# Preparing the next layer's feed-forward weights inside a pass, and copying its vectors on ScalarE in every pass

## What was changed

`between` is gone. The second pass of each layer (p = 1, 9, ... 41) is a pass of its own in the programs of SyncE, GpSimd, VectorE and ScalarE, called `turn`. In it SyncE loads W1 ahead of its first unit's windows and W2 behind them, ScalarE copies `w1h` in the third unit, and GpSimd makes `w1l` at the end of the fourth. `vec` is copied by ScalarE, not by VectorE, at the end of every pass. TensorE's program is the same.

```diff
-def passes(eng, body, between=None, ending=None):
+def passes(eng, body, turn=None, ending=None):
-    for t in range(2):
-        body(t)
-    if between is None and ending is None:
+    body(0)
+    if turn is None:
+        body(1)
         with eng.Fori(2, PASSES) as t:
             body(t)
...
     else:
+        turn(1)
         with eng.Fori(0, LAYERS - 1) as l:
-            between(l)
-            with eng.Fori(0, LPASS) as g:
+            with eng.Fori(0, LPASS - 1) as g:
                 body(l * LPASS + (g + 2))
-        between(LAYERS - 1)
...
+            turn(l * LPASS + (LPASS + 1))
...
 # SyncE
+            def next_w2(p):
+                if not isinstance(p, int):
+                    l = p >> 3
+                    sp.wait_ge(f_x, l * LPASS + (FCREDIT - LPASS))
+                    sp.sem_inc(sp_go, 1)
+                    sp.wait_ge(ld_w2, l * 48)
+                    sp.sem_inc(sp_go, 1)
+                    load_w2(bound(l, LAYERS - 1), bound(l & 1, 1))
+            def next_w1(p):
+                if not isinstance(p, int):
+                    sp.wait_ge(w1_split, p >> 3)
+                    sp.sem_inc(sp_go, 1)
+                    load_w1(bound(p >> 3, LAYERS - 1))
...
-            def between(l):
-                if not isinstance(l, int):
-                    sp.wait_ge(w1_split, l + 1)
-                    sp.sem_inc(sp_go, 1)
-                    load_w1(l + 1)
...
 # GpSimd
             def first_half(ff, at):
                 pool.wait_ge(u_y, nu(at))
+                pool.sem_inc(pool_go, 1)
                 pool.tensor_copy(lnz[:, 0:PAIR, 0:64], x[:, at_batch(ff.batch, PAIR), 0:64]).then_inc(f_z0, 1)
...
                     if k == 3 and live_ff(p, 1):
                         rsqrt_of(Ff(p, 1).n + LN_FF)
-            def between(l):
-                pool.wait_ge(w1_hi, l + 1)
-                pool.tensor_tensor(w1l[:, :], w1st[:, :], w1h[:, :].bitcast(F32), ALU.subtract).then_inc(w1_split, 1)
+                    if k == 3 and turn:
+                        split_w1(p)
...
 # VectorE
-            def between(l):
-                dve.tensor_copy(vec[:, :].unsqueeze(1), vec_all[:, at_batch(l, 1), :]).then_inc(vec_done, 1)
-                dve.wait_ge(vec_done, l + 1)
-                dve.sem_inc(dve_go, 1)
...
 # ScalarE
             def take_xfT(ff):
                 act.wait_ge(f_T, ff.n)
+                act.wait_ge(vec_done, ff.n)
...
+            def split_w1(p):
+                act.wait_ge(ld_w1, (p >> 3) * 16 + 16)
+                if not isinstance(p, int):
+                    act.wait_ge(f_ab, (p - 2) * FB + FB)
+                act.activation(w1h[:, :], w1st[:, :], ACT.Copy).then_inc(w1_hi, 1)
+            def layer_vectors(ff, p):
+                if live_ff(p, 2):
+                    act.wait_ge(f_h, Ff(p, 2).n * FB)
+                act.activation(vec[:, :].unsqueeze(1), vec_all[:, at_batch(ff.layer, 1), :], ACT.Copy).then_inc(vec_done, 1)
...
                     if k == 2 and live(p, k, 0):
                         split_wq(p + LPASS, bound(((p >> 3) + 1) & 1, 1), bound(p % LPASS, LPASS - 1))
+                    if k == 2 and turn:
+                        split_w1(p)
+                    if k == 3 and live_ff(p, 1):
+                        layer_vectors(Ff(p, 1), p)
...
-            def between(l):
-                act.wait_ge(vec_done, l + 1)
-                act.wait_ge(ld_w1, l * 16 + 16)
-                act.activation(w1h[:, :], w1st[:, :], ACT.Copy).then_inc(w1_hi, 1)
```

More of the change, by code:

```diff
@@ L130, in __init__ @@
         self.layers = ((t - back) >> 3) + 1
+        self.layer = bound((t - back) >> 3, LAYERS - 1)
         self.slot = bound(((t - back) >> 3) & 1, 1)
@@ L139, in live_ff @@
     return not isinstance(t, int) or 0 <= t - back < PASSES
-def passes(eng, body, between=None, ending=None):
-    for t in range(2):
-        body(t)
-    if between is None and ending is None:
+def passes(eng, body, turn=None, ending=None):
+    body(0)
+    if turn is None:
+        body(1)
         with eng.Fori(2, PASSES) as t:
             body(t)
-    elif between is None:
-        with eng.Fori(2, PASSES - LPASS + 2) as t:
-            body(t)
     else:
+        turn(1)
         with eng.Fori(0, LAYERS - 1) as l:
-            between(l)
-            with eng.Fori(0, LPASS) as g:
+            with eng.Fori(0, LPASS - 1) as g:
                 body(l * LPASS + (g + 2))
-        between(LAYERS - 1)
-    body = body if ending is None else ending
-    if between is not None or ending is not None:
+            turn(l * LPASS + (LPASS + 1))
+        body = body if ending is None else ending
         with eng.Fori(0, LPASS - 2) as g:
@@ L411, in build @@
         pe_go = sem("pe_go")
+        pool_go = sem("pool_go")
         sp_go = sem("sp_go")
@@ L600, in next_weights, with body @@
                 load_wq(bound(p + (LPASS + 1), LPASS * (LAYERS + 1)))
-            def body(p, ending=False):
+            def next_w2(p):
[11 more added lines that the diff above has]
+                    load_w1(bound(p >> 3, LAYERS - 1))
+            def body(p, turn=False, ending=False):
                 for k in range(UPER):
                     at = Unit(p, k)
+                    if turn and k == 0:
+                        next_w1(p)
                     if live(p, k, 0):
@@ L616, in body @@
                         store(Ff(p, 2))
-            def between(l):
-                if not isinstance(l, int):
-                    sp.wait_ge(w1_split, l + 1)
-                    sp.sem_inc(sp_go, 1)
-                    load_w1(l + 1)
[L623 to L627, removed]
+                    if k == 0 and turn:
+                        next_w2(p)
             for b in range(2):
@@ L638, in store, with turn @@
                 sp.dma_start(ov[:, at_batch(ff.batch, PAIR), :], ybuf[:, at_batch(ff.batch, PAIR), :]).then_inc(st_out, 16)
+            def turn(p):
+                body(p, turn=True)
             def ending(p):
-                body(p, True)
+                body(p, ending=True)
             ov = out.rearrange("b p d -> p b d")
-            passes(sp, body, between, ending)
+            passes(sp, body, turn, ending)
             sp.wait_ge(ld_wq, 16 * (LPASS + 1 + PASSES))
@@ L753, in first_half @@
                 pool.wait_ge(u_y, nu(at))
+                pool.sem_inc(pool_go, 1)
                 pool.tensor_copy(lnz[:, 0:PAIR, 0:64], x[:, at_batch(ff.batch, PAIR), 0:64]).then_inc(f_z0, 1)
+            def split_w1(p):
+                pool.wait_ge(w1_hi, (p >> 3) + 1)
+                pool.tensor_tensor(w1l[:, :], w1st[:, :], w1h[:, :].bitcast(F32), ALU.subtract).then_inc(w1_split, 1)
             def split_xf(ff):
@@ L795, in _, with turn @@
             xT_low(1, 2)
+            def turn(p):
+                body(p, turn=True)
             def ending(p):
-                body(p, True)
-            passes(pool, body, between, ending)
+                body(p, ending=True)
+            passes(pool, body, turn, ending)
         @block.vector
@@ L1171, in body, with turn @@
                         last_apply(Ff(p, 2))
-            def between(l):
-                dve.tensor_copy(vec[:, :].unsqueeze(1), vec_all[:, at_batch(l, 1), :]).then_inc(vec_done, 1)
-                dve.wait_ge(vec_done, l + 1)
-                dve.sem_inc(dve_go, 1)
+            def turn(p):
+                body(p, turn=True)
             def ending(p):
-                body(p, True)
+                body(p, ending=True)
             dve.wait_ge(kept, GROUPS)
-            passes(dve, body, between, ending)
+            passes(dve, body, turn, ending)
             dve.wait_ge(f_x, FCREDIT + PASSES)
@@ L1398, in gelu, with split_w1, body @@
                                bias=b1g[0:cn, j:j + 1]).then_inc(f_gel, 1)
-            def body(p):
+            def split_w1(p):
+                act.wait_ge(ld_w1, (p >> 3) * 16 + 16)
[6 more added lines that the diff above has]
+                act.activation(vec[:, :].unsqueeze(1), vec_all[:, at_batch(ff.layer, 1), :], ACT.Copy).then_inc(vec_done, 1)
+            def body(p, turn=False):
                 for k in range(UPER):
@@ L1451, in _, with turn @@
                 take_xT3(b, (PT3, QKB[1])[b][:, 0:P], b + 1)
-            passes(act, body, between)
+            def turn(p):
+                body(p, turn=True)
+            passes(act, body, turn)
         @block.tensor
```

## What the kernel has to compute

```python
def ffn_layer(x, g, bln, W1, b1, W2, b2):
    mu = x.mean(-1, keepdims=True)
    var = ((x - mu) ** 2).mean(-1, keepdims=True)
    xn = (x - mu) / jnp.sqrt(var + 1e-05) * g + bln
    hg = xn @ W1 + b1
    a, gate = jnp.split(hg, 2, -1)
    return a * jax.nn.gelu(gate, approximate=False) @ W2 + b2
...
for i in range(DEPTH):                       # DEPTH = 6
    x = attn_layer(shift_tokens(x), Wqkv[i], q_scale[i], k_scale[i], Wo[i]) + x
    x = ffn_layer(shift_tokens(x), ln_g[i], ln_b[i], W1[i], b1[i], W2[i], b2[i]) + x
```

## Where the time went without the edit

| | before |
|---|---|
| time, median of 3 (lowest to highest) | 2062.14 us (2061.8 to 2063.75) |
| profiled execution, its own time | 2060.89 us |
| its span | 2058.7 us |
| TensorE matmul busy | 1888.3 us, 92% |
| VectorE busy | 1565.0 us, 76% |
| ScalarE busy | 1444.8 us, 70% |
| GpSimd busy | 1169.2 us, 57% |
| chain that ended last | PE 61%, DVE 16%, issue 12%, ACT 3% |

### Its profile

The page is one execution under the profiler, slowest core; times in us unless marked ns, Lnnn a source line. Parts: engine busy times, 40 slices in busy tenths (PEclk is TensorE's granted clock), DMA queues, the critical chain, the costliest instruction groups (busy, mean ns, idle before and its releaser), DMA issues.

```text
span 2058.7 us, 94810 instructions
## 1 busy us (share of the span) xinstructions
PE 1888.3 (92%) x35512; PEld 1552.7 (75%) x35512; DVE 1565.0 (76%) x3109; ACT 1444.8 (70%) x3337; POOL 1169.2 (57%) x1212
## 2 busy tenths in 40 slices
PE   4599999368999999999999999999999999999995
PEld 3488888346788878788788878788887878877774
DVE  4544444666888888888888888888888888888884
ACT  1255555355787878887787888788787878877773
POOL 1011111365666676766667676766767676676762
PEclk9799999779999999999999999999999999999998
DMA  4000000023232232223232322323233322323231
GB/s 129 4 6 5 5 3 4 20 55 76 67 76 67 73 78 71 72 67 76 68 81 68 74 72 68 81 69 75 66 74 78 73 71 68 75 65 77 68 75 35
DMA packets 178597, 125.43 MB, mean 61 GB/s; under 512 B 67477, under 2 KB 177278, under 8 KB 178302
## 3 DMA queue, kind: packets, MB, share of 16 engines
q1 hardware_dynamic: 178558, 124.93, 24.5%
HBM read 24.66 MB, written 1.05 MB: 12 GB/s over the span
## 4 chain that ended last, share of the span: by engine, by line
PE 61%; DVE 16%; issue 12%; ACT 3%; POOL 1%; DVEq 1%; DMA 0%; ACTq 0%; POOLq 0%; SPq 0%
PE psum L1661 7%; PE psum L1663 6%; PE psum L1749 6%; PE psum L1662 6%; DVE rt L1016 5%; PE psum L1686 5%; PE psum L1732 4%; PE psum L1708 4%; PE psum L1740 4%; PE psum L1780 4%; DVE lnx L1093 3%; PE psum L1612 3%; PE psum L1619 2%; DVE ssq L1024 2%; PE psum L1719 2%
## 5 line engine op out<-in xcount | busy, mean ns | idle before, releaser
L732 POOL TENSOR_TENSOR ra<-rt 128x512 f32<-128x512 f32 x384 | 492.4, 1282 | 431.4 <-DVE rt L1016 431.3
L1016 DVE TENSOR_TENSOR rt<-psum,rot_tab 128x1024 f32<-128x1024 f32 x384 | 468.0, 1219 | 127.9 <-ACT sq L1339 126.6
L740 POOL TENSOR_TENSOR qks<-ra,rn 128x512 f32<-128x512 f32 x384 | 393.0, 1045 | 69.0 <-ACT rn L1380 64.2
L1661 PE MATMUL psum<-wh,xTh 128*128 (+1 forms) x576 | 281.4, 489 | 7.6 <-DVE rt L1016 6.1
L1024 DVE TENSOR_REDUCE ssq<-sq 128x8 f32<-128x512 f32 x384 | 259.1, 675 | 0.0
L1339 ACT ACTIVATE sq<-psum 128x512 f32<-128x512 f32 x384 | 229.6, 598 | 28.4 <-PE psum L1663 22.5
L1686 PE MATMUL psum<-ident,qks 128*128 128x128 f32 x1536 | 237.8, 278 | 1.4 <-POOL qks L740 1.3
L1344 ACT ACTIVATE qkT<-psum 128x512 f32<-128x512 f32 x384 | 231.8, 604 | 3.0 <-PE psum L1686 2.7
L1663 PE MATMUL psum<-wh,xTl 128*128 (+1 forms) x576 | 230.3, 400 | 0.0
L1662 PE MATMUL psum<-wl,xTh 128*128 (+1 forms) x576 | 228.0, 396 | 0.0
L1749 PE MATMUL psum<-wo,oT 128*128 (+1 forms) x1536 | 218.2, 285 | 7.9 <-issue 1.4
(11 more groups left out here) (164 smaller groups left out, 4095.4 us busy)
## 6 DMA issues: line engine op xcount, KB each, us to landing
vw<-v SPq DMA_DIRECT2D x1152, 65.0 KB, 2.0
vw<-v SPq DMA_DIRECT2D x384, 32.5 KB, 1.9
wst<-in_w_qkv_chunks SPq DMA_DIRECT2D x57, 192.0 KB, 2.4
xin<-x SPq DMA_DIRECT2D x100, 32.0 KB
xin<-x SPq DMA_DIRECT2D x100, 31.8 KB
wo<-in_w_o_chunks SPq DMA_DIRECT2D x48, 64.0 KB, 2.0
lnz<-x SPq DMA_DIRECT2D x96, 31.8 KB
wkv<-in_L_xattn_Wkv SPq DMA_DIRECT2D x1, 2048.0 KB, 10.7
```

The source lines that it names most:

```text
L732: pool.tensor_tensor(halves(ra[:, ab, :]), halves(rt[:, ab, 0, :]), halves(rt[:, ab, 1, :])[:, :, ::-1, :], ALU.add).then_inc(add_done, 1)
L740: pool.tensor_tensor(qks[:, ab, :].rearrange("p (g d) -> p g d", d=DH), ra[:, ab, :].rearrange("p (g d) -> p g d", d=DH), rn[:, ab, :].uns ...
L1016: dve.tensor_tensor(rt[:, ab, :, :].rearrange("p c (a h d) -> p c a h d", h=HQ, d=DH), qk_bank.rearrange("p (a h d) -> p a h d", h=HQ, d=D ...
L1661: pe.matmul(ps, xh, whi, start=True, stop=False)
```

## Timing with the edit

New time over old: 0.9965, so close to no change.

| | before | after |
|---|---|---|
| time, median of 10 (lowest to highest) | 2062.66 us (2058.04 to 2066.32) | 2055.74 us (2050.74 to 2058.71) |
| ratio, 95% interval | | 0.9965 (0.9954 to 0.9977) |
| span of the profiled execution | 2058.7 us | 2055.2 us |
| ScalarE busy | 1444.8 us | 1449.5 us |
| VectorE busy | 1565.0 us | 1571.1 us |

The account below looks back on a forecast made before the run. TensorE-bound, fed by a ring of short waits on the other engines. 14.3 us removed, 1.2 us given back for GpSimd and W1 copy, about 1 us for 48 copies: net 12 off 2062.1, likeliest 2050 us, between 2045 and 2059.

Parts of the forecast that it names:

- The turn between two layers: Between layers: the pass containing the turn takes 34.96 us against 32.58, so 2.38 us each; six removed give 14.3 us.
- The W1 copy of 0.77 us on ScalarE: ScalarE's W1 copy moves behind the third unit's weight split, into 0.82 us idle, so its 0.77 us is nearly free.
- the one on GpSimd: W1 subtraction (1.63 us) at pass end: first add 0.9 us late, 0.3 us left at scaling, most not reaching TensorE.
- The 48 copies of the vectors on ScalarE: At every pass end on ScalarE, into 1.01 us idle: 48 vector copies with their waits cost about 1 us.
- The strongest way to the other side: Vector copy at every pass end not absorbed: 0.4 us in 48 passes, 19.2 against 13.1 us gained, 2068 us; slower 0.06.

## Review

### Why the prediction was right, and which of its steps failed

The forecast was 2050 us, 12 us less than before; measured were 2055.74 us, 6.9 us less. The change wins because ScalarE no longer waits between two layers for VectorE's copy of the vectors; it wins little more than half of the forecast mainly because GpSimd's W1 subtraction, left at the pass end, makes two operations of VectorE (`lnx`, which normalize the input of the feed-forward block) 1.1 us longer together at each turn from the second on. The direction and the range of 2045 to 2059 us held, the size did not. Point by point:

- The turn between two layers was read to cost 2.38 us, with ScalarE's wait for VectorE's copy of the vectors as its cause, 14.3 us for six turns. This held. With the vectors' part of the change alone (ScalarE makes this copy in every pass, the W1 work stays between the passes) the kernel took 2054.80 us (0.9958 of the time before), as much gain as with all of it; with the weights' part alone (VectorE still makes the copy) it took 2061.56 us (0.9987, interval up to 1.0002). The copy itself takes 0.17 us. What cost was its place: it stood last in VectorE's pass, behind the statistics, and ScalarE could not begin the next pass until then, 3.11 us idle. With the whole change and the W1 subtraction one unit (a quarter of a pass) earlier, the six passes behind the turns took 201.0 us together, 14.8 us less than before.
- The W1 copy of 0.77 us on ScalarE was taken as part of the turn that its new place gives back. It held only for the kernel before. Once the wait is gone the copy costs almost nothing in its old place too: with it left between the passes, the pass behind a turn took 34.02 us, against 33.90 with it moved. Whether this stays so where the subtraction no longer holds the pass was not tried.
- The step that failed is the one on GpSimd: that its W1 subtraction, left at the pass end, would delay the first add by about 0.9 us, leave about 0.3 us of that at the scaling, and that most of this would not reach TensorE. The sum gave it 1.2 us for six turns, the W1 copy included. In place at the pass end instead of one unit earlier it cost 6.3 us in the six passes behind the turns (207.3 against 201.0), 1.1 us at each of the middle ones. Along GpSimd's own program it cost nothing: the first add was 0.6 us late and the scaling started 5.93 us after the statistics with and without it. The loss came another way, which the forecast did not follow: with GpSimd's gap closed, VectorE's two `lnx` operations ran under GpSimd's work without a break and took 2.31 us where they take 1.18, and TensorE's transposes of `lnx`, which waited 0.78 us for them, and the whole feed-forward block stand behind them. With the subtraction cut to two columns (later layers then use low parts of W1 that are not their own) the pass behind a turn fell from 33.90 to 32.80 us and the kernel to 2050.69 us. With the whole subtraction one unit earlier the pass fell to 32.78 us as well; the kernel's median was 2053.25 us, 2.5 us under the change with overlapping intervals.
- The rows of before could not show this loss, and this is the main point. There the subtraction stood inside ScalarE's wait (GpSimd began it at 1028.12, and VectorE's next product came only at 1029.31), so it was hidden, and the `lnx` pair took 1.17 us. Taking one wait away laid open what had run in its shadow.
- The 48 copies of the vectors on ScalarE were put at 1 us. In the changed kernel no cost of them can be seen: the ordinary passes took 32.64 us with them and 32.64 with the weights' part alone, which lacks them, and the last five full passes 33.72 us in both. On the kernel before, they left the ordinary passes at 32.60 us, but the last five full passes took 33.89 us in place of 33.67, about 1.1 us together in one trace each; why there and not in the changed kernel is open.
- Not foreseen: the weights' part lengthens the pass that holds a turn by 0.23 us and every ordinary pass by about 0.03 us, 2 us in all. A kernel with this part and without the 48 copies has both, so it is not the copies. Which piece of it does so (the loads of W1 and W2 between the windows, the semaphore step in `first_half`, the longer programs) was not tried.

That the kernel with the two-column subtraction came to 2050.69 us, so near the forecast of 2050, has luck in it: the 2 us that were not foreseen stood against 1 us for copies that showed no cost and 1.2 us for a subtraction that this kernel hardly makes.

The strongest way to the other side, that a copy at the end of every pass would not be absorbed and cost 19 us, did not come: ScalarE still had 1.01 us idle behind the copy, and with the vectors' part alone the ordinary passes took 32.60 us as before.

### What to carry to other kernels

A wait between two stages can hide other work that would be late without it. Before a gain is summed, put the wait to zero and lay the rows of every engine side by side from there: what ran in its shadow becomes the next limit, here 1.1 of 2.3 us. And look for what a busier GpSimd does to VectorE's operations and not only to those that wait for it. Here the same 1.65 us of GpSimd's work cost 1.1 us ahead of VectorE's `lnx` pair and nothing one unit earlier, and a tiny copy that starts a pass was cheapest on the engine that reads it first.

### What the runs showed of the hardware

How long VectorE's `lnx` takes depends on GpSimd. Each is a tensor_scalar of 128x128 f32 from SBUF to SBUF. The timeline of VectorE near the end of the changed kernel shows a pair while GpSimd is idle:

```profile
2014.76 0.61 DVE L1111 TENSOR_SCALAR lnx<-lnz,lnmv,lnrs 128x128 f32<-128x128 f32 x2 [0.66 <-POOL lnrs L696]
```

0.61 us alone, 1.18 us with one `ra` of GpSimd over its first part, 2.31 us with GpSimd at work throughout. The two of the last case one by one, from the view of that line for the stretch behind the turn (duration in ns, least/median/most, first and last start):

```profile
L1111 DVE TENSOR_SCALAR lnx<-lnz,lnmv,lnrs x2: 1181/1194/1206, 1027.1 to 1028.3; 128x128 f32<-128x128 f32 x2
```

The first, of 1206 ns, ended at 1027.13 + 1.21 = 1028.34, 0.1 us behind the end of the `ra` pair (1028.24). The pair ended at 1027.13 + 2.31 = 1029.44, again about 0.1 us behind the first `qks` (1028.31 and half of 2.04). Each lasted until GpSimd's operation of that moment was over. VectorE's operations under the subtraction itself, a product read from PSUM (1.23 us) and a reduction (0.68 us), were no longer than elsewhere. The Trainium skill, page "SBUF — State Buffer", section "Who interferes with whom", has it that a tensor_scalar can run in a mode that takes a pair of ports which VectorE shares with GpSimd, that whoever is first keeps the pair for its whole instruction, and that reductions do not contend. By that rule an `lnx` waits for the GpSimd operation that runs when it comes, and the second of a pair escapes only if GpSimd has a gap; the trace agrees roughly: each `lnx` outlasts the GpSimd operation of that moment by 0.1 us, where half of the 0.61 us that a pair takes alone would be 0.3, and the second began 0.05 us ahead of the recorded start of `qks`; GpSimd's spans are rough. That VectorE's operation was held by the ports, and not by something else of GpSimd's work, rests on this rule; the runs show only that the time goes when the overlap goes.

The profiled execution of the change ended on a lower granted clock of TensorE than that of the kernel before. The stretch of TensorE around the last products (us, PE busy (x), granted clock, DMA share, GB/s) and the last W2 products in its timeline, in the kernel before:

```profile
2047.00:2054.00 7.00, 4.52 (x27) 0.81 0.00 0
```
```profile
2050.99 1.60 PE L1780 MATMUL psum<-w,hT 128*128 128x128 f32 x12 [1.08 <-DVE hT L1101]
```

and in the changed one:

```profile
2042.10:2049.10 7.00, 5.91 (x26) 0.50 0.00 0
```
```profile
2046.15 2.93 PE L1811 MATMUL psum<-w,hT 128*128 128x128 f32 x12 [1.07 <-DVE hT L1119]
```

0.50 is the lower of the two levels, 1.2 GHz. TensorE had been idle for 7.35 us shortly before, in both kernels nearly alike (7.15 us before). It stayed at the lower level through the last twelve products in one and not in the other: 2.93 against 1.60 us. In the changed kernel it had fallen already before that idle time: from 2028 to 2030 us the granted clock was 0.80 and from 2030 to 2032 us 0.50, while TensorE made the last products with Wo, and VectorE's add waited 3.34 us for them; in the kernel before the clock was 1.00 there (2034 to 2036 us) and the add waited 2.61 us. Together that is 2 us of the difference between the two traces. In the same way the first 70 us had a granted clock of 0.88 in the traces of before, after and the vectors alone, 0.80 with two columns and with the earlier subtraction, and 0.74 with the weights alone, and the layers then began at 493.6 to 493.9, 496.8 to 496.9 and 499.3 us, though nothing in the source of that part differs between these kernels. With one trace of each it is not shown whether the execution or the kernel decides it. This is as large as the change itself; so here the lengths of the passes within a trace tell more than single spans.
